# Decoder layer on eight cores: subtracting group 0's row maxima by matmul in PSUM

**Profile.** One profiled execution on the slowest core, in us unless ns is written; L12 is line 12 of the kernel. 1 busy time (PEld: TensorE's weight loads), 2 busy tenths in 40 slices (PEclk: granted clock), 3 DMA queues, 4 the chain that ended last, 5 costly groups with the idle time before them and its releaser, 6 DMA issues.

```text
span 206.4 us, 3322 instructions; the slowest of 8 cores (202.0 to 206.4 us)
## 1 busy us (share of the span) xinstructions
PE 152.2 (74%) x858; PEld 67.4 (33%) x863; DVE 161.5 (78%) x260; ACT 103.7 (50%) x169; POOL 112.2 (54%) x63
## 2 busy tenths in 40 slices
PE   4899999499259419546653988586669989998960
PEld 1463344023011102204322214232341743576630
DVE  5073599993896999999999999999997559854353
ACT  2149334830638873777474657556660136755110
POOL 1199002659984639886749999996740120032111
PEclk9999999956957976988995599999985999999555
DMA  4700279948945007881189600000110000000001
GB/s 107 210 0 0 65 133 219 201 163 152 207 118 140 0 2 154 240 230 25 20 266 210 139 0 0 0 3 10 23 21 2 2 0 3 0 3 27 24 18 38
DMA packets 15588, 16.37 MB, mean 79 GB/s; under 512 B 4809, under 2 KB 9362, under 8 KB 15570
## 3 DMA queue, kind: packets, MB, share of 16 engines
q1 hardware_dynamic: 15282, 15.89, 32.3%
q10 hardware_dynamic: 288, 0.26, 0.7%
HBM read 6.58 MB, written 0.66 MB: 35 GB/s over the span
## 4 chain that ended last, share of the span: by engine, by line
PE 26%; DVE 26%; issue 16%; SPq 13%; DMA 6%; POOL 5%; ACT 5%; DVEq 1%; POOLq 0%; ACTq 0%
DVE st L983 12%; SPq L293 5%; DVE st L991 5%; SPq L300 5%; POOL dbu L1225 4%; DMA u_rep<-u 3%; PE ps L448 3%; DVE nmax L1034 3%; SPq L307 3%; PE ps L441 2%; DMA x_in<-in_x_dram 2%; PE ps L425 2%; PE ps L612 2%; PE ps L601 2%; PE ps L480 2%
## 5 line engine op out<-in xcount | busy, mean ns | idle before, releaser
L1225 POOL TENSOR_TENSOR dbu<-u_rep,b_rep 128x1024 f32<-128x1024 f32 x30 | 70.3, 2361 | 25.9 <-DMA u_rep<-u 16.9
L983 DVE TENSOR_TENSOR_SCAN st<-ps,dbu 128x512 f32<-128x512 f32 x64 | 74.7, 1207 | 7.0 <-ACT ps L705 6.5
L705 ACT ACTIVATE ps<-dt_rep,a_rep 128x504 f32<-128x504 f32 x60 | 40.5, 683 | 23.1 <-DVE st L983 22.8
L655 PE MATMUL ps<-st,ysel 128*32 128x512 f32 x128 | 29.9, 764 | 11.4 <-DVE st L991 11.4
L991 DVE TENSOR_TENSOR st<-st,ps 128x1024 f32<-128x1024 f32 x24 | 28.6, 1195 | 0.0
L1251 POOL TENSOR_TENSOR rstd<-var_eps,minus_half 128x2 f32<-128x2 f32 (+1 forms) x9 | 7.2, 804 | 34.4 <-DVE var_eps L1008 34.4
L1233 POOL TENSOR_TENSOR st<-st,c_rep 128x1024 f32<-128x1024 f32 x8 | 18.9, 2359 | 4.5 <-DVE st L983 4.5
L601 PE MATMUL ps<-ident,pr 128*128 128x128 f32 x64 | 9.3, 280 | 7.2 <-DVE att L1048 5.7
L693 ACT ACTIVATE prT<-ps 128x512 f32<-128x512 f32 x16 | 9.0, 591 | 9.0 <-PE ps L601 8.1
L655 PEld LDWEIGHTS ps<-st,ysel 128*32 128x32 f32 x128 | 4.1, 119 | 29.1 <-issue 29.0
L776 ACT ACTIVATE pr<-pr 128x1024 f32<-128x1024 f32 x8 | 8.5, 1058 | 6.1 <-DVE pr L1039 6.1
(11 more groups left out here) (153 smaller groups left out, 233.6 us busy)
## 6 DMA issues: line engine op xcount, KB each, us to landing
dt_rep<-dt SPq DMA_DIRECT2D x16, 256.0 KB, 4.7
u_rep<-u SPq DMA_DIRECT2D x16, 256.0 KB, 5.1
c_rep<-bc_rows SPq DMA_DIRECT2D x8, 256.0 KB, 4.9
b_rep<-bc_rows SPq DMA_DIRECT2D x7, 256.0 KB, 4.2
x_in<-in_x_dram SPq DMA_DIRECT2D x2, 256.0 KB, 4.8
w_conv<-in_L_attn_conv_w_dram SPq DMA_DIRECT2D x1, 512.0 KB
ctx_in<-in_ctx_dram SPq DMA_DIRECT2D x2, 256.0 KB, 4.7
k_bd<-kT SPq DMA_DIRECT2D x32, 16.0 KB
```

What stands on the lines that cost most here:

```text
L655: last = mm(ps[j * C32:(j + 1) * C32, Y_BANK, :], ysel[:, :], st[:, states(s), c * R:(c + 1) * R], start=False, stop=q == NQ - 1, skip_gro ...
L705: A(da[:, c, :].rearrange("p (b s) -> p b s", b=NB)[:, :, 1:], src.rearrange("p (b s) -> p b s", b=NB)[:, :, 1:], ACT.Exp, scale=a_rep[:, ...
L983: V.tensor_tensor_scan(st[:, states(s), c * R:(c + 1) * R], da[:, c, :], dbu[:, s % NDB, c * R:(c + 1) * R], 0.0, ALU.mult, ALU.add).then_ ...
L1225: Q.tensor_tensor(dbu[:, s % NDB, :].rearrange("p (c r) -> p c r", c=2), u_rep[:, first:first + 2, :], b_rep[:, q, :].unsqueeze(1).to_broa ...
```

**Old kernel.**

| | before |
|---|---|
| median of 3 runs | 208.67 us (208.6 to 209.33) |
| profiled execution | 207.96 us, span of its slowest core 206.4 us |
| TensorE (PE) busy | 152.2 us, 74% |
| VectorE (DVE) busy | 161.5 us, 78% |
| ScalarE (ACT) busy | 103.7 us, 50% |
| GpSimd (POOL) busy | 112.2 us, 54% |
| chain that ended last | PE 26%, DVE 26%, issue 16%, SPq 13% |
| maxima, L1034, 8 of them | 9.7 us, 1210 ns each |
| subtraction, L1039, 8 of them | 9.8 us, 1225 ns each |
| exponential, L776, 8 of them | 8.5 us, 1058 ns each |

**Task.**

```python
# x, ctx: (128 sequences, 64 positions, 128 channels); 16 heads of 8 channels
score = einsum('bhqd,bhkd->bhqk', q @ Wq.T + bq, k @ Wk.T + bk) / sqrt(8)
score = where(mask == 0, -1e9, score)
out   = einsum('bhqk,bhkd->bhqd', softmax(score, axis=-1), v @ Wv.T + bv)
x     = layernorm(x + out @ Wo.T + bo)
# before it: x = layernorm(x + ssm(x)), after it: x = layernorm(x + tanh(ffn(x)))
```

**Patch.** It acts on group 0 alone. VectorE only reduces the maxima (negated). TensorE transposes them to 16 rows (`mt`), ScalarE copies those to SBUF (`nmaxT`), and TensorE adds them to the scores where they lie, with one matmul on each bank against a pattern of ones cut from the identity (`less`). ScalarE's exponential then reads PSUM and writes `pr`. The transposed maxima use part of `x2T`. The jobs of later tiles stand at later steps, and group 0's divisions and copies come one step later. Group 1 is computed as before.

```diff
+        23: [("mt0", 0, 7), ("less0", 0, 4)],
+        24: [("sc1", 0, 4), ("pt0", 0, 6), ("pt1", 0, 7)],
+        25: [("y0", 1, 3), ("mt1", 0, 7), ("less1", 0, 4), ("pv0", 0, 6)],
+        26: [("sc2", 0, 4), ("pt2", 0, 7), ("pt3", 0, 6)],
+        27: [("mt2", 0, 6), ("less2", 0, 4), ("pv1", 0, 7)],
+        28: [("sc3", 0, 4), ("pt4", 0, 6), ("pt5", 0, 7)],
+        29: [("mt3", 0, 7), ("less3", 0, 4), ("pv2", 0, 6)],
+        30: [("pt6", 0, 7), ("pt7", 0, 6)],
+        31: [("pv3", 0, 7)],
...
+                if kind == "mt":
+                    released(pe, f"sc{c}", g)
+                    nc.tensor.transpose(bank[0:H, 0:P], nmax[:, c % 2, :], ident[:, :]).then_inc(work_ready, 1)
+                if kind == "less":
+                    released(pe, f"mt{c}", g)
+                    for half in range(2):
+                        heads = ident[0:H, half * HP:(half + 1) * HP].unsqueeze(2).to_broadcast([H, HP, S])
+                        last = mm(ps[:, bank_of(name, g) + half, :], nmaxT[:, c % 2, :], heads, start=False, stop=True,
+                                  skip_group_check=True)
+                    last.then_inc(work_ready, 1)
...
+                if g == 0:
+                    held(f"less{i}", 0)
+                    bank = bank_of(f"less{i}", 0)
+                    read_out(A(pr[:, i % 2, :, :], ps[:, bank:bank + 2, :], ACT.Exp), f"less{i}", 0)
...
+                if s in (24, 26, 28, 30):
+                    exp_probs(0, (s - 24) // 2)
+                if s in (25, 27, 29, 31):
+                    copy_probs(0, (s - 25) // 2)
                 if s in (23, 25, 27, 29):
-                    exp_probs(0, (s - 23) // 2)
-                if s in (24, 26, 28, 30):
-                    copy_probs(0, (s - 24) // 2)
+                    copy(f"mt{(s - 23) // 2}", 0, nmaxT[:, (s - 23) // 2 % 2, :])
...
+                if g == 0:
+                    read_out(V.tensor_reduce(nmax[:, i % 2, :], src, AX.X, ALU.max, negate=True), f"sc{i}", g)
+                    return
...
-                if s in (25, 27, 29):
-                    divide(0, (s - 25) // 2)
+                if s in (26, 28, 30):
+                    divide(0, (s - 26) // 2)
```

More of the change, by code:

```diff
@@ L119, in decoder_layer @@
     BEGUN = {("pt6", 1): ("woa", 1), ("pv3", 1): ("wob", 1), ("x2trb", 1): ("ffnb", 1)}
-    JOBS = [(name, g, (bank, bank + 1) if name[:2] == "sc" else (bank,)) for s in sorted(WORK) for name, g, bank in WORK[s]]
+    JOBS = [(name, g, (bank, bank + 1) if name[:2] in ("sc", "le") else (bank,)) for s in sorted(WORK) for name, g, bank in WORK[s]]
     PLACE = {(name, g): place for place, (name, g, _) in enumerate(JOBS)}
@@ L214, in decoder_layer @@
         x2T = sb("x2T", [P, R])
+        nmaxT = x2T[0:H, 0:2 * P].rearrange("p (i m) -> p i m", i=2)
         x2 = sb("x2", [P, NP, D])
@@ L596, in work @@
                     last.then_inc(work_ready, 1)
+                if kind == "mt":
[8 more added lines that the diff above has]
+                    last.then_inc(work_ready, 1)
                 if kind == "pt":
-                    pe.wait_ge(pr_ready, g * NP + c // 2 + 1)
+                    if g == 0:
+                        released(pe, f"less{c // 2}", 0)
+                    else:
+                        pe.wait_ge(pr_ready, c // 2 + 1)
                     for i in range(NP):
@@ L773, in exp_probs @@
             def exp_probs(g, i):
-                released(act, f"sc{i}", g)
-                A(pr[:, i % 2, :, :], pr[:, i % 2, :, :], ACT.Exp).then_inc(pr_ready, 1)
+                if g == 0:
+                    held(f"less{i}", 0)
+                    bank = bank_of(f"less{i}", 0)
+                    read_out(A(pr[:, i % 2, :, :], ps[:, bank:bank + 2, :], ACT.Exp), f"less{i}", 0)
+                else:
+                    released(act, f"sc{i}", g)
+                    A(pr[:, i % 2, :, :], pr[:, i % 2, :, :], ACT.Exp).then_inc(pr_ready, 1)
             def copy_probs(g, i):
@@ L1033, in less_maxima @@
                 unit = g * NP + i
+                if 2 <= unit < NP + 2:
+                    dve.wait_ge(work_ready, ready(f"mt{unit - 2}", 0))
+                if g == 0:
+                    read_out(V.tensor_reduce(nmax[:, i % 2, :], src, AX.X, ALU.max, negate=True), f"sc{i}", g)
+                    return
                 V.tensor_reduce(nmax[:, i % 2, :], src, AX.X, ALU.max, negate=True).then_inc(max_ready, 1)
@@ L1037, in less_maxima @@
                     dve.wait_ge(work_ready, ready(f"pt{2 * ((unit - 2) % NP) + 1}", (unit - 2) // NP))
-                dve.wait_ge(max_ready, unit + 1)
+                dve.wait_ge(max_ready, i + 1)
                 read_out(V.tensor_tensor(pr[:, i % 2, :, :].rearrange("p c (h s) -> p (c h) s", s=S), src,
```

**After the run.** Slower: a run takes 2.9% more time than it did.

The kernel became slower. Beside the kernel before, the median is 215.01 us (213.76 to 218.23) against 208.63 us, a ratio of 1.0293 with a 95% interval of 1.0193 to 1.0394. In a second set of runs, all on one chip, it is 215.09 us (213.77 to 217.67) against 207.40 us (207.19 to 207.56), a ratio of 1.0320 with an interval of 1.0300 to 1.0341. The medians are over all runs and the ratios over the fast ones alone, those in which no die and no launch lagged, so a ratio is not the quotient of its medians.

What follows compares the result with a forecast made beforehand. VectorE was taken to bound the kernel from about 120 to 158 us; 4.6 us saved against 4.7 us of new waits left 208.6 us, no change, the tail deciding the rest, with a range of 206.8 to 210.6 us.

Steps and rivals of the forecast that it cites:

- Its own case for slower: Tail: the clock falls with the last tile's later jobs still ahead of the last y; 210.8 us; slower in all 0.35.
- VectorE's bound before: From about 120 to 158 us VectorE has almost no idle time, so it bounds the kernel there.
- new waits use up the gain: Group 0's four tiles: 4.7 us of new VectorE waits for scores cancel the 4.6 us saved.
- gains 4.6 us if nothing makes it wait: Four subtractions taken off VectorE, worth about 1.15 us each back to back, 4.6 us in all.
- The two matmuls: TensorE's two subtracting matmuls of 512 columns for a tile, while the score banks are held: 2.1 us.
- The waits before the second, third and fourth reduction: VectorE waits for scores held up by longer-held banks and TensorE's other jobs: 1.7, 1 and 2 us.
- the sum: Waits of 4.7 us use up the gain, so the last product by c ends near 158.2 us as before.
- I count waits of 1 us before the third and 2 us before the fourth; together 4.7 us of new waits: Later rounds: y, v and transpose jobs stand ahead on TensorE; with 1.7 us before the second reduction, 4.7 us.
- 8 to 9 us of TensorE's work for a round: Later rounds between reductions: TensorE's work including y, v and transpose jobs, about 8 to 9 us.
- the tail: Around the last y, near 157.5 us: more TensorE work before it may hold the clock, giving back 1 us or more; otherwise backlog costs 1 to 3.

**Why the prediction was wrong.**

It said 208.6 us, no change, with 206.8 to 210.6 us; measured were 215.0 and 215.1 us in two sets of runs, 2.9% and 3.2% slower. Its own case for slower, 210.8 us, lay just outside its range.

**The main cause.** The change hands the bound of the stretch between the first maxima and the last y from VectorE to TensorE, and TensorE runs 13 of its 46 us at half clock. Over it VectorE's busy time fell from 37.9 to 33.4 us and TensorE's rose from 29.6 to 40.4 us, while the stretch grew from 40.1 to 46.2 us. TensorE works through its list in order, and the score banks stay held through transpose, copy, subtraction and exponential, so the list shows up as waits of VectorE: 12.3 us against 1.4. The hand-over shows on cores with different clocks. From the third maxima to the fourth the kernel before took 8.65 us at a granted clock of 1.00 and of 0.64; the changed one took 10.75 us at 1.00 and 12.03 at 0.87. With the subtracting matmuls cut from 512 columns to 2, and all else of the change left in, the stretch took 38.9 us on cores of ordinary clock, less than the 40.0 before, and the clock over it was 0.96 in place of 0.85. So the gain was there to be had, with less work on TensorE and its clock held; that run does not part the two.

**How much is the clock.** This is an estimate, from core 0 of the changed kernel and from cores that ran the same part at full clock. From the first maxima to the second it took 8.6 us and from the third to the fourth 12.0 us; core 6 of the same execution ran both at a clock of 1.00, in 7.2 and 10.75 us, so 1.4 and 1.3 us less. The part behind the fourth maxima took 17.1 us at 0.79. At 0.98 it took 13.3 us, but only with the division moved, which may account for up to 1.4 us of the difference by itself (a wait of TensorE for a bank that went with it). Together this is 5 to 6.5 us, of 6.0 us lost. At full clock the new list would then cost about what the four subtractions save.

**Right: VectorE's bound before, and that new waits use up the gain.** It was said that VectorE, almost without idle time, gains 4.6 us if nothing makes it wait. The saving is about 1.3 us a tile, 5.2 us. The two matmuls were put at 2.1 us and took 1.95. The waits before the second, third and fourth reduction were foreseen at 1.7, 1 and 2 us, 4.7 in all. With more warming matmuls, on cores whose clock held until the fourth scores were made, they were 1.5 to 1.6, 0.7 and 2.6 us, 4.8 to 5.0 in all. That the sum comes so near is in part luck, as it left out a wait told below.

**Wrong: the step "I count waits of 1 us before the third and 2 us before the fourth; together 4.7 us of new waits".** The three waits were 2.92, 0.98 and 3.87 us, 7.8 in all, and with those behind them the new waits came to 11.0 us. Three things were missing:

- The clock inside the rounds. Every job was priced at full clock. The granted clock fell to half near 125.3 and 145.7 us, just as the second and the fourth scores were made: 2.9 us for mask and scores in place of 1.6, twice. TensorE had been busy 3.09 of the 4.30 us before the first fall and 4.03 of the 4.70 before the second.
- The v products. VectorE waited 1.53 and 1.99 us for them before the last two divisions, the one at half clock and the other behind a stretch of it; no term stood for them. Where the clock held in this part, with short subtracting matmuls or with the division moved, these two waits were gone.
- A bank. The sum had 8 to 9 us of TensorE's work for a round and no wait of TensorE in it. In fact the second transpose job of a tile waits for the bank that VectorE's division of the previous tile reads, 1.65 us between the third and the fourth scores, and all behind it in the list comes later. The wait is as old as the kernel before (1.72 us there), but there VectorE did not wait for what stood behind it. With the division put ahead of the next reduction, and nothing else altered, the stretch took 41.1 to 41.8 us in place of 46.1 on cores of ordinary clock, but only about 0.6 us of that came before the fourth maxima; the rest came in the last part, where the clock then held. With the later places alone, and the subtraction back on VectorE, the kernel still took 1.6% longer than before (212.84 us, ratio 1.0132 to 1.0192): TensorE then idled 4.69 us for that same division.

**Wrong: the tail.** It was left open whether more work holds the clock, "and gives back 1 us or more". The clock was at 0.52 from 155.8 to 162.5 us with TensorE busy throughout, and the last product by c ended 43.1 us after the first maxima, where the sum had it where it was before (38.2). The case named as the strongest way to slower was this one, the clock falling with the last tile's jobs still ahead; its price of 2.2 us was a third of the loss.

**Not foreseen: the slowest core.** Before, the cores took 39.7 to 40.8 us for the stretch, whatever their clock; after, 45.6 to 51.9 us. The metric takes the slowest. On a chip where some cores had a lower clock from early on (0.71 between 60 and 110 us), moving only the division brought ordinary cores to spans of 203 to 207 us, and the kernel to 216.4 us, since low-clock cores needed 213 to 214.

The two repairs overlap and do not add: cutting the matmuls gives back 7.2 us and moving the division about 4.4 us, of 6.1 us lost. What stays open is why the clock falls where it does, and what each repair would give if the clock stayed the same. More warming matmuls removed the falls at the scores, but the fall behind them came earlier, and the stretch still took 43.3 to 46.6 us on ordinary cores. The changed kernel itself was not run on the chip with the low-clock cores, so what the repairs give back is taken across two chips.

**What to carry to other kernels.**

Before moving work from a bound engine to one that is three quarters busy, write out the receiving engine's list between two hand-overs, with every bank it waits for, and price it at the lower clock too. When a job is put later, look for what its result frees: here a 0.5 us division put later held up TensorE for up to 4.7 us, against 1.7 before. While VectorE bound the stretch, all cores took 39.7 to 40.8 us at any of their clocks. Bound by TensorE it took 45.6 to 51.9 us, and of such a spread the slowest core counts.

**What the runs showed of the hardware.**

A matmul over 16 rows is no cheaper than one over 128. The instructions on core 0 after that use the transposed maxima (duration in ns, least, median and most):

```profile
L610 PEld LDWEIGHTS ps<-ident,x2T x16: 181/184/185, 122.0 to 154.2; 16*128 16x128 f32 x16
L610 PE MATMUL ps<-ident,x2T x16: 587/587/663, 122.1 to 154.6; 16*128 16x512 f32 x16
```

The same view of a 128-row matmul, that of the keys:

```profile
L559 PEld LDWEIGHTS ps<-ctxT,wT x4: 186/239/338, 80.2 to 119.3; 128*128 128x128 f32 x4
L559 PE MATMUL ps<-ctxT,wT x4: 592/646/1082, 80.2 to 119.8; 128*128 128x512 f32 x4
```

At their shortest, 16 rows took 587 ns and 128 rows 592 ns, and the loads of the weights 181 and 186 ns. By the Trainium skill (TensorE: Matmul & The Clock Gate, section "LDWEIGHTS (loading the stationary operand)"), the columns of the weights set the time of the load and not the rows; the trace agrees.

The clock fell while TensorE was mostly busy, as told above: to 0.51 after 3.09 us of work in 4.30 us, to 0.52 after 4.03 in 4.70. The Trainium skill (TensorE: Matmul & The Clock Gate, section "What's actually happening") has two states of the clock, 1.2 GHz when idle and 2.4 GHz when busy. The two levels are seen here, but in the 4.3 and 4.7 us ahead of these falls TensorE had no idle piece longer than 0.62 us.

Cores of one chip were granted different clocks for the same instructions: 0.69 to 0.73 against 0.81 to 0.84 between 60 and 110 us, ahead of anything that the edits touch. The kernel before lost little to it (208.71 us with all cores there, against 207.4 us on a chip without such cores), and the edits bound by TensorE about 6 to 7 us in the stretch (48.3 against 41.1 to 41.8 us with the division moved, 44.8 against 38.9 us with short matmuls).
